# Routed expert answers: weighed on the way out and summed in DRAM by adding scatters, in place of two rows per token that a later stage weighs and adds

## The chip, the cores and the metric

The kernel runs on one core of one Trainium2 chip. Its time is device microseconds for one whole execution; the time of the kernel before is the median of three runs, 2754.31 us (2748.04 to 2757.7). The profile is one execution of the same program; TensorE is PE, VectorE DVE, ScalarE ACT, GpSimd POOL, SyncE SP. SPq and POOLq are the engines' instruction queues, and "DMA to landing" is the time from a transfer's issue to its arrival.

## What is computed

Two macaron layers over 16 sequences of 512 tokens with 128 features. The change lies in the second layer's mixtures of experts, which stand on both sides of a gated linear attention:

```python
x = x + 0.5 * _L0_ffn_ref(_layernorm(x), ...)      # low-rank mixture
x = x + _L0_attn_ref(_layernorm(x), ...)           # causal attention
x = x + 0.5 * _L0_ffn_ref(_layernorm(x), ...)
x = x + 0.5 * _L1_ffn_ref(_layernorm(x), ...)      # "ffn1a"
x = x + _L1_attn_ref(_layernorm(x), ...)           # "gla", a scan over tokens
x = x + 0.5 * _L1_ffn_ref(_layernorm(x), ...)      # "ffn1b"

def _L1_ffn_ref(u, ...):                           # 2 shared experts, 8 routed
    h_s = _experts_mlp(u, shared weights).sum(axis=-2)
    scores = jax.nn.sigmoid(u @ centroids)
    gpk, i_topk = jax.lax.top_k(scores, 2)
    gk = gpk / scores.sum(axis=-1, keepdims=True)
    routed_topk = the answers of the two chosen experts
    h_r = (gk[..., None] * routed_topk).sum(axis=-2)
    return u + h_s + h_r
```

## The kernel before

The tokens live in SBUF as `m.x`, 64 tiles of 128 tokens by 128 features. Six sub-layers run one after the other. `expert_stage` is called twice, as ffn1a and as ffn1b, and does its work in units.

**Shared units.** The first 32 units are 16 items of 512 tokens by two shared experts. Beside them the routing is worked out: the two best experts of each token and their weights `gk`. Each token's normalised row goes twice into the DRAM tensor `slots`, grouped by expert, by indirect DMAs of POOL (`scatter`, L1279). A row of `slots`, a "line", has 132 columns: 128 features, the token's number (column D), the expert of its second choice (D + 1) and two unused ones. `residual` then adds the shared answers to `m.x` and signals `x_done`.

**Routed blocks.** Then come 39 blocks of 512 lines, each of one expert. For block j:

- SP loads its lines (`lines_of`, L1220, 264 KB, four buffers) and the weights of block j (`weights_of`, L1211, 1 MB, three buffers). The weight load of block j waits for `yT_ready` of block j - 3, and stands in SP's queue behind the lines of block j.
- PE turns the lines (L1406), does the matrices up and down (L1445 to L1462), and turns the answer back into rows.
- DVE (`targets`) works out the DRAM row to which each answer goes, `out_row`: a token's number, plus 8192 where this expert is its second choice. `split` prepares the halves of the matrices' inputs.
- ACT does, in this order for each unit, the four activations `gelu`, `rows_out` of block j - 2 (L1360, PSUM to the row buffer `y_rows`, of which there are three), `evacuate` of block j - 1 (L1354, which signals `yT_ready`) and `turned` of block j + 2 (L1327).
- POOL scatters the 512 rows of 512 bytes with four indirect DMAs (`answer`, L1290).

What holds POOL and ACT back is written out by hand:

```python
def answer(j):                                   # POOL
    pool.wait_ge(row_ready, j + 1)
    pool.wait_ge(target_ready, j + 1)
    for t in range(G): pool.indirect_dma_start(out=ex.answers[:, :], ...)
def rows_out(j):                                 # ACT
    act.wait_ge(outT_psum, S + j + 1)
    if j >= ROW_RING:
        act.wait_ge(answered[j % ROW_RING], (j // ROW_RING) * G * 16)
```

So an answer's landing is waited for when its row buffer is filled again, three blocks later. After the last block SP waits for all landings.

**Where the answers are used.** `answers` has two rows for each token. In the scan stage `gla`, for each of the 16 sequences, SP loads both sets (two loads of 256 KB), ACT weighs them by `gk` (`weigh_answers`, L1915, eight instructions), POOL adds them to `m.x` (`add_answers`, L1846 and L1848), and only then the layer norm of that sequence may run (L2036). It does so one sequence ahead of the scan; the last two turns of the loop have nothing more to load. In ffn1b's tail SP loads 16 pieces of 512 KB, DVE does 128 weighed adds (`add_answers`, L1672), and SP stores eight pieces of `m.x` to `out` (L1251, L1261).

## Time and profile before

| What | Value |
|---|---|
| time, median of three runs | 2754.31 us |
| profiled execution, first to last instruction | 2751.6 us |
| PE busy | 2275.7 us, 83% |
| DVE busy | 1961.6 us, 71% |
| ACT busy | 1449.9 us, 53% |
| POOL busy | 1262.5 us, 46% |
| moved by DMA | 222.37 MB, 81 GB/s over the span |
| read from and written to DRAM | 136.75 MB and 57.32 MB |

By the windows of the trace the stretch from 1260 to 1486 us holds ffn1a's shared units, 1486 to 1760 its routed blocks, 1760 to 2190 the scan stage, 2190 to 2422 and 2422 to 2696 the same two parts of ffn1b, and 2696 to 2752 the tail. In the tail DVE is busy for 34.9 of 56 us and the DMA engines move 225 GB/s; TensorE does nothing.

How to read it: a busy share is an average over stages with different limits, so it names no bound by itself. Whether a piece of work matters is read in its own stretch, from the wait that ends last there.

### The profile page before, as it was taken

To read this page: it belongs to the slowest core of one execution; us is meant where nothing else is said; L and a number is where in the kernel's file an instruction comes from. 1 tells how busy PE (TensorE), PEld (TensorE's weight loads), DVE (VectorE), ACT (ScalarE), POOL (GpSimd) and SP (SyncE) were. 2 spreads that over 40 slices of the span, in tenths; PEclk is the share of its full clock that TensorE was granted. 3 is DMA by queue.
4 is the path that set the end of the run, shared out by engine and by line. 5 is a ranking of instruction groups with operands and counts; after the bars stand their busy time and mean duration, and the time that the engine had idled before them with its cause. 6 is when DMAs were issued, how large, how long until landed. Compare 5 with 4: busy or idle time off the path is not lost. (4 is left out here: it accounts for less than half of the span.)

```text
span 2751.6 us, 50793 instructions
## 1 busy us (share of the span) xinstructions
PE 2275.7 (83%) x14828; PEld 1676.2 (61%) x14828; DVE 1961.6 (71%) x5225; ACT 1449.9 (53%) x2918; POOL 1262.5 (46%) x1094
## 2 busy tenths in 40 slices
PE   6568999899898996868997999479988799799990
PEld 5535555555555554757776777367777677677770
DVE  6666676676766665769885777368887888676775
ACT  4204454555555554666765666345453777466660
POOL 3342221231222122626874555457775387645551
PEclk8758999999999998888998999789999889899995
DMA  2022122212211222520124666310100111356656
GB/s 67 15 34 38 25 35 31 33 25 37 37 25 30 36 33 51 173 74 28 42 77 169 222 221 214 105 31 23 30 15 0 40 39 46 132 184 217 212 201 184
DMA packets 140590, 222.37 MB, mean 81 GB/s; under 512 B 21326, under 2 KB 100992, under 8 KB 129883
## 3 DMA queue, kind: packets, MB, share of 16 engines
q1 hardware_dynamic: 122203, 185.46, 25.1%
q0 software_dynamic: 18176, 34.14, 3.7%
q8 instruction: 127, 2.08, 0.3%
q14 instruction: 84, 0.69, 0.1%
HBM read 136.75 MB, written 57.32 MB: 71 GB/s over the span
## 5 line engine op out<-in xcount | busy, mean ns | idle before, releaser
L955 DVE TENSOR_REDUCE attn_rowmax<-psum 128x1 f32<-128x512 f32 (+3 forms) x748 | 457.2, 637 | 260.9 <-PE psum L796 258.0
L740 ACT ACTIVATE attn_probs<-psum 128x512 f32<-128x512 f32 (+1 forms) x704 | 384.8, 560 | 463.1 <-PE psum L859 453.1
L794 PE MATMUL psum<-attn_ks,attn_qs 72*128 72x512 bf16 (+3 forms) x1088 | 312.8, 323 | 32.4 <-DVE attn_rowmax L955 26.3
L857 PE MATMUL psum<-attn_qs,attn_ks 75*128 75x512 bf16 (+3 forms) x1024 | 289.7, 315 | 31.8 <-issue 19.3
L796 PE MATMUL psum<-attn_mask_qk,attn_ident_b 128*128 128x128 bf16 x1088 | 223.6, 231 | 0.0
L1290 POOL DMA_INDIRECT experts_answers<-ffn1b_y_rows,ffn1b_out_row x156 | 155.8, 999 | 141.9 <-ACT ffn1b_y_rows L1360 104.1
L1290 POOL DMA_INDIRECT experts_answers<-ffn1a_y_rows,ffn1a_out_row x156 | 156.9, 1006 | 139.6 <-ACT ffn1a_y_rows L1360 99.7
L655 POOL TENSOR_TENSOR attn_rstd<-attn_var_eps,minus_half 128x4 f32<-128x4 f32 x18 | 18.4, 1019 | 421.5 <-DVE attn_var_eps L932 421.5
L859 PE MATMUL psum<-attn_mask_kq,attn_ident_b 128*128 128x128 bf16 x1024 | 206.1, 226 | 0.0
L794 PEld LDWEIGHTS psum<-attn_ks,attn_qs 72*128 72x128 bf16 x1088 | 112.3, 103 | 134.6 <-DVE attn_rowmax L955 82.4
L1658 DVE TENSOR_TENSOR ffn1a_hl<-ffn1a_h,ffn1a_hh 128x1024 fp32r<-128x1024 f32 x142 | 174.0, 1225 | 10.9 <-issue 0.4
L1658 DVE TENSOR_TENSOR ffn1b_hl<-ffn1b_h,ffn1b_hh 128x1024 fp32r<-128x1024 f32 x142 | 174.1, 1226 | 10.6
L1862 POOL TENSOR_TENSOR gla_state<-gla_state,gla_qT 128x512 f32<-128x512 f32 x128 | 160.9, 1279 | 39.1 <-DVE gla_state L2097 38.3
L1279 POOL DMA_INDIRECT experts_slots<-ffn1b_xs,ffn1b_rows x128 | 153.7, 1201 | 38.5 <-issue 38.2
L1279 POOL DMA_INDIRECT experts_slots<-ffn1a_xs,ffn1a_rows x128 | 153.6, 1200 | 38.5 <-issue 38.5
L857 PEld LDWEIGHTS psum<-attn_qs,attn_ks 75*128 75x128 bf16 x1024 | 103.8, 101 | 104.4 <-issue 43.6
L2097 DVE TENSOR_TENSOR_SCAN gla_state<-psum,gla_pT 128x512 f32<-128x512 f32 x128 | 149.0, 1204 | 8.9 <-ACT gla_pT L1901 5.8
L874 PE MATMUL psum<-attn_probs,attn_v_aug 128*32 128x512 f32 (+3 forms) x2048 | 151.1, 435 | 5.0 <-ACT attn_probs L740 5.0
L665 POOL TENSOR_TENSOR attn_qparts<-attn_q_rot,attn_q_rot_sin 128x512 bf16<-128x512 f32 x18 | 22.8, 1264 | 265.0 <-DVE attn_q_rot_sin L949 248.2
L1980 PEld LDWEIGHTS psum<-gla_w_orep,gla_state 128*128 128x128 f32 x1088 | 131.8, 195 | 13.4 <-issue 7.7
L1980 PE MATMUL psum<-gla_w_orep,gla_state 128*128 128x128 f32 x1088 | 135.0, 278 | 4.1 <-POOL gla_state L1862 4.1
L1656 DVE CAST ffn1b_hh<-ffn1b_h 128x1024 fp32r<-128x1024 f32 x142 | 100.0, 704 | 49.5 <-ACT ffn1b_h L1334 49.5
(425 smaller groups left out, 6433.2 us busy)
## 6 DMA issues: line engine op xcount, KB each, us to landing
ffn1a_w_ring<-experts_packed SPq DMA_DIRECT2D x39, 1026.5 KB, 5.1
ffn1b_w_ring<-experts_packed SPq DMA_DIRECT2D x39, 1026.5 KB, 5.1
attn_qs<-attn_qparts SPq DMA_DIRECT2D x216, 64.0 KB
attn_ks<-attn_kparts SPq DMA_DIRECT2D x216, 64.0 KB
ffn1a_x_in<-experts_slots SPq DMA_DIRECT2D x39, 264.0 KB, 4.8
ffn1b_x_in<-experts_slots SPq DMA_DIRECT2D x39, 264.0 KB, 4.8
gla_answers<-experts_answers SPq DMA_DIRECT2D x32, 256.0 KB, 3.0
ffn1b_h<-experts_answers SPq DMA_DIRECT2D x16, 512.0 KB, 5.5
```

The costliest lines, as they stand in the source:

```text
L740: act.activation(probs[:, slot_of(j), 0:n], ps_exp[j % 2][:, 0:n], ACT.Exp, scale=SCALE).then_inc(exp_ready, 1)
L794: pe.matmul(out, qs[k][0:K_QK, 4 * g + hh, qt * P:(qt + 1) * P], ks[k][0:K_QK, 4 * g + hh, 0:n_keys], start=True, stop=False)
L796: last = pe.matmul(out[:, qt * P:n_keys], ident_b[:, :], mask_qk[:, :], start=False, stop=True)
L857: pe.matmul(out, ks[k][:, 4 * g + hh, kt * P:(kt + 1) * P], qs[k][:, 4 * g + hh, kt * P:N], start=True, stop=False)
L859: last = pe.matmul(out[:, 0:P], ident_b[:, :], mask_kq[:, :], start=False, stop=True)
L874: last = pe.matmul(ps_o[g % 2][32 * hh:32 * hh + 32, kt * P:N], v_aug[k][:, kt, 4 * g + hh, :], probs[:, slot_of(g * RING + f), at:at + n] ...
L955: dve.tensor_reduce(rowmax[:, NT - 1 - w, h:h + len(heads)], score_bank(n, j)[:, 0:len(heads) * width_of(w)].rearrange("p (a c) -> p a c", ...
L1279: pool.indirect_dma_start(out=ex.slots[:, :], out_offset=bass.IndirectOffsetOnAxis(ap=rows[:, g, k, at:at + 1], axis=0), in_=xs[:, r % XS_ ...
L1290: pool.indirect_dma_start(out=ex.answers[:, :], out_offset=bass.IndirectOffsetOnAxis(ap=out_row[:, j % OUT_RING, t:t + 1], axis=0), in_=y_ ...
L1658: dve.tensor_tensor(hl[:, u % 2, cs, :], h[:, u % 2, cs, :], hh[:, u % 2, cs, :].bitcast(F32), ALU.subtract).then_inc(split_ready, 1)
L1862: pool.tensor_tensor(state[k][:, v, :], state[k][:, v, :], qT[k][:, :], ALU.mult).then_inc(term_ready, 1)
L1980: last = pe.matmul(ps_o[:, t, :], state[1 - k][:, v, t * P:(t + 1) * P], w_orep[:, v, :] if v < DH else w_o[:, :], start=(v == 0), stop=(v ...
```

## The change

- The DRAM tensor `answers` (2 x 8192 rows) becomes `sums` (8192 rows and 512 that nobody reads). SP writes `m.x` into it as the base, 16 stores of 256 KB per stage, each after the `x_done` of its item: 12 ahead of the routed part, 4 between the lines and the weights of block 3. They signal `based`.
- `gk` travels in the two unused columns of a line. `targets` takes from them the `weight` of each row for this block's expert, and `rows_out` multiplies by it: four instructions of 128 by 128, each with its scale, in place of one of 128 by 512.
- `answer` scatters with an addition in DRAM. Both rows of a token now go to one row of `sums`. Each block's answers wait until all of the block before have landed; the first waits for `based`. Lines that belong to no token go to the 512 unread rows, where before they were out of bounds and dropped.
- The scan stage loads `m.x` from `sums`, one load of 256 KB per sequence, and its layer norm waits for that load; weighing and adding are gone from ACT and POOL there. Its loops run without a special last turn.
- ffn1b's output is eight copies of 512 KB from `sums` to `out`, DRAM to DRAM.

```diff
+                def base_of(i):
+                    sp.wait_ge(x_done, i + 1)
+                    sp.dma_start(base_view[:, i * G:(i + 1) * G, :], x_tiles(i)).then_inc(based, 16)
+
+                for i in range(S - 4):
+                    base_of(i)
                 sp.wait_ge(jump_ready, 1)
...
                 for j in range(BLOCKS):
                     lines_of(j)
+                    if j == W_RING:
+                        for i in range(S - 4, S):
+                            base_of(i)
                     if j >= W_RING:
                         weights_of(j)
...
-                    answers_of(0)
-                    answers_of(1)
-                    for q in range(TILES // PASS):
-                        sp.wait_ge(answers_used, q + 1)
-                        if q + 2 < TILES // PASS:
-                            answers_of(q + 2)
-                        sp.dma_start(out_view[:, q * PASS:(q + 1) * PASS, :],
...
+                    for q in range(PIECES):
+                        sp.dma_start(flat[q * size:(q + 1) * size].rearrange("(p n) -> p n", p=P),
+                                     sums[q * size:(q + 1) * size].rearrange("(p n) -> p n", p=P)).then_inc(stored, 16)
...
                 def answer(j):
+                    if j == 0:
+                        pool.wait_ge(based, 16 * S)
+                    else:
+                        pool.wait_ge(answered[(j - 1) % ROW_RING], ((j - 1) // ROW_RING + 1) * G * 16)
                     pool.wait_ge(row_ready, j + 1)
                     pool.wait_ge(target_ready, j + 1)
                     for t in range(G):
                         pool.indirect_dma_start(
-                            out=ex.answers[:, :],
+                            out=ex.sums[:, :],
                             out_offset=bass.IndirectOffsetOnAxis(ap=out_row[:, j % OUT_RING, t:t + 1], axis=0),
                             in_=y_rows[:, j % ROW_RING, t, :], in_offset=None,
-                            bounds_check=2 * ex.TOKENS - 1, oob_is_err=False
+                            bounds_check=ex.TOKENS + ex.BLOCK - 1, compute_op=ALU.add
                         ).then_inc(answered[j % ROW_RING], 16)
...
-                    act.activation(y_rows[:, j % ROW_RING, :, :], tiles(ps_out), ACT.Copy).then_inc(row_ready, 1)
+                    act.wait_ge(target_ready, j + 1)
+                    for t in range(G):
+                        last = act.activation(y_rows[:, j % ROW_RING, t, :], tiles(ps_out)[:, t, :], ACT.Copy,
+                                              scale=weight[:, j % OUT_RING, t:t + 1])
+                    last.then_inc(row_ready, 1)
...
+                        dve.tensor_copy(xs[:, r % XS_RING, :, D + 2:D + 4], gk[:, half, :])
...
-                    dve.tensor_scalar(target[:, 0, :], lines[:, :, D + 1], expert_at[:, j:j + 1], float(ex.TOKENS),
-                                      ALU.is_equal, ALU.mult)
...
+                    for k, op in enumerate((ALU.not_equal, ALU.is_equal)):
+                        dve.scalar_tensor_tensor(out=share[:, k, :], in0=lines[:, :, D + 1], scalar=expert_at[:, j:j + 1],
+                                                 in1=lines[:, :, D + 2 + k], op0=op, op1=ALU.mult)
...
+                    dve.tensor_tensor(weight[:, j % OUT_RING, :], share[:, 0, :], share[:, 1, :], ALU.add)
...
-            for s in range(NB):
-                if s >= 2:
-                    sp.wait_ge(x_ready, s - 1)
-                for k in range(2):
...
+            for s in range(NB + 2):
+                if s >= X_SEMS:
+                    sp.wait_ge(x_in[s % X_SEMS], s // X_SEMS * 16)
+                at = min(s, NB - 1) * SEQ
+                sp.dma_start(x_of[:, m.first + s * NT:m.first + (s + 1) * NT, :],
+                             ex.sums[at:at + SEQ, :].rearrange("(t p) d -> p t d", p=P)
+                             ).then_inc(x_in[s % X_SEMS], 16)
```

The first place is POOL's queue at the start of ffn1a's routed part, before; a scatter into `experts_slots` is one of tokens, one into `experts_answers` one of answers, and a row with x3 stands for three more of the same block.

```order
L1279 DMA experts_slots<-ffn1a_xs,ffn1a_rows 70144x132 [waits ffn1a_rows_ready]
L1279 DMA experts_slots<-ffn1a_xs,ffn1a_rows 70144x132 x15
L1290 DMA experts_answers<-ffn1a_y_rows,ffn1a_out_row 16384x128 [waits ffn1a_target_ready,ffn1a_row_ready]
L1290 DMA experts_answers<-ffn1a_y_rows,ffn1a_out_row 16384x128 x3
L1290 DMA experts_answers<-ffn1a_y_rows,ffn1a_out_row 16384x128 [waits ffn1a_target_ready,ffn1a_row_ready]
L1290 DMA experts_answers<-ffn1a_y_rows,ffn1a_out_row 16384x128 x3
```

The same place now (`answered0` to `answered2` count the landings of the three row buffers):

```order
L1278 DMA experts_slots<-ffn1a_xs,ffn1a_rows 70144x132 x15
L1293 DMA experts_sums<-ffn1a_y_rows,ffn1a_out_row 8704x128 [waits ffn1a_target_ready,ffn1a_row_ready,ffn1a_based]
L1293 DMA experts_sums<-ffn1a_y_rows,ffn1a_out_row 8704x128 x3
L1293 DMA experts_sums<-ffn1a_y_rows,ffn1a_out_row 8704x128 [waits ffn1a_target_ready,ffn1a_row_ready,ffn1a_answered0]
L1293 DMA experts_sums<-ffn1a_y_rows,ffn1a_out_row 8704x128 x3
L1293 DMA experts_sums<-ffn1a_y_rows,ffn1a_out_row 8704x128 [waits ffn1a_target_ready,ffn1a_row_ready,ffn1a_answered1]
L1293 DMA experts_sums<-ffn1a_y_rows,ffn1a_out_row 8704x128 x3
```

The scatters stand where they stood and are as many; the first of each block has one wait more, on the landings of the block before or, for the first block, on the base.

The second place is ACT's queue over one routed block, before; `h` is the activation of a block's middle layer, `y_rows` the row buffer, `yT` the answer before it is turned, `xTh` the next input.

```order
L1334 ACTIVATE ffn1a_h<-psum,ffn1a_w_ring 128x512 [waits ffn1a_split_ready,ffn1a_h_psum]
L1334 ACTIVATE ffn1a_h<-psum,ffn1a_w_ring 128x512 [waits ffn1a_h_psum]
L1360 ACTIVATE ffn1a_y_rows<-psum 128x512 [waits ffn1a_answered2,ffn1a_outT_psum]
L1354 ACTIVATE ffn1a_yT<-psum,ffn1a_w_ring 128x512 [waits ffn1a_outT_psum,ffn1a_y_psum]
L1327 ACTIVATE ffn1a_xTh<-psum 128x512 [waits ffn1a_h_psum,ffn1a_inT_psum]
```

And now:

```order
L1337 ACTIVATE ffn1a_h<-psum,ffn1a_w_ring 128x512 [waits ffn1a_split_ready,ffn1a_h_psum]
L1337 ACTIVATE ffn1a_h<-psum,ffn1a_w_ring 128x512 [waits ffn1a_h_psum]
L1365 ACTIVATE ffn1a_y_rows<-psum,ffn1a_weight 128x128 [waits ffn1a_target_ready,ffn1a_answered2,ffn1a_outT_psum]
L1365 ACTIVATE ffn1a_y_rows<-psum,ffn1a_weight 128x128 x3
L1357 ACTIVATE ffn1a_yT<-psum,ffn1a_w_ring 128x512 [waits ffn1a_outT_psum,ffn1a_y_psum]
L1330 ACTIVATE ffn1a_xTh<-psum 128x512 [waits ffn1a_h_psum,ffn1a_inT_psum]
```

One instruction became four in the same place, and waits for the block's targets too; its wait on the row buffer was there already.

The third place is the end of SP's queue, ffn1b's tail, before (`h` is the SBUF buffer that the answers are loaded into there):

```order
L1251 DMA ffn1b_h<-experts_answers 128x8x128 x2
L1261 DMA out<-x 128x8x128
L1251 DMA ffn1b_h<-experts_answers 128x8x128 x2
L1261 DMA out<-x 128x8x128 x3
L1199 UNCONDITIONAL_BRANCH
```

And now:

```order
L1218 TENSOR_LOAD ffn1b_jump
L1218 ISA x2
L1219 ISA
L1219 DMA ffn1b_x_in<-experts_slots 128x528
L1209 TENSOR_LOAD ffn1b_jump
L1209 ISA x2
L1210 ISA
L1210 DMA ffn1b_w_ring<-experts_packed 128x2053
L1260 DMA out<-experts_sums 16x8192 x8
L1198 UNCONDITIONAL_BRANCH
```

Loads and stores in turn became eight copies in a row, straight behind the last block's transfers.

## Rows read from the trace of the kernel before

**Rows 1.** Stretches: length; PE, PEld, DVE, ACT, POOL busy; PEclk, DMA share, GB/s.

```profile
1300.00:1400.00 100.00, 92.35 (x472) 75.35 (x471) 84.31 (x310) 77.97 (x140) 81.08 (x67) 0.93 0.13 43
...
1487.00:1737.00 250.00, 232.60 (x1121) 182.57 (x1120) 177.55 (x317) 157.74 (x245) 140.64 (x141) 1.00 0.65 219
```

**Rows 2.** Groups of TensorE, 1487 to 1737: busy, mean ns | idle before, releaser.

```profile
L1406 PE MATMUL psum<-ident,ffn1a_x_in 128*128 128x128 f32 x140 | 22.7, 285 | 17.4 <-DMA ffn1a_x_in<-experts_slots 17.3
```

**Rows 3.** The scatters of answers of both stages: ns min/median/max, first and last start.

```profile
L1290 POOL DMA_INDIRECT experts_answers<-ffn1a_y_rows,ffn1a_out_row x156: 967/974/1877, 1486.5 to 1757.1; - x156
L1290 POOL DMA_INDIRECT experts_answers<-ffn1b_y_rows,ffn1b_out_row x156: 967/974/1598, 2422.1 to 2694.0; - x156
```

**Rows 4.** One block in order of time: start, us, engine, line, [idle before].

```profile
1565.39 0.97 POOL L1290 DMA_INDIRECT experts_answers<-ffn1a_y_rows,ffn1a_out_row  x1 [2.44 <-ACT ffn1a_y_rows L1360]
...
1566.67 0.69 ACT L1354 ACTIVATE ffn1a_yT<-psum,ffn1a_w_ring 128x512 f32<-128x512 f32 x1 [2.05 <-PE psum L1462]
...
1567.34 0.16 DVE L1647 TENSOR_TENSOR ffn1a_out_row<-ffn1a_target 128x4 uint32<-128x4 f32 x1
...
1568.11 0.34 SPq L1211 DMA_DIRECT2D ffn1a_w_ring<-experts_packed  x1
...
1569.22 0.97 POOL L1290 DMA_INDIRECT experts_answers<-ffn1a_y_rows,ffn1a_out_row  x1 [0.30 <-issue]
...
1570.97 0.59 ACT L1360 ACTIVATE ffn1a_y_rows<-psum 128x512 f32<-128x512 f32 x1
...
1572.33 1.13 POOL L1290 DMA_INDIRECT experts_answers<-ffn1a_y_rows,ffn1a_out_row  x1 [2.13 <-ACT ffn1a_y_rows L1360]
```

**Rows 5.** Landings after issue of the scatters of 1565.39, 1569.22 and 1576.35.

```profile
DMA to landing us min/median/max: 2.2/2.2/2.2
...
DMA to landing us min/median/max: 5.3/5.3/5.3
...
DMA to landing us min/median/max: 4.5/4.5/4.5
```

**Rows 6.** Chain that ended last, where the tail begins: start, us, what.

```profile
2693.98 2.08 DMA experts_answers<-ffn1b_y_rows,ffn1b_out_row
...
2696.20 0.39 SPq L1251
```

**Rows 7.** Start of the scan stage in order of time.

```profile
1775.35 4.78 ACT L1915 ACTIVATE gla_answers<-gla_answers,experts_gk 128x128 f32<-128x128 f32 x16 [24.74 <-DMA gla_answers<-experts_answers]
...
1780.58 0.87 DVE L2036 BATCH_NORM_STATS2 gla_stats<-x 128x6 f32<-128x128 f32 x4 [14.23 <-POOL x L1848]
```

**Rows 8.** DMA queues and issues, 1487 to 1737: KB each, us to landing.

```profile
q0 software_dynamic: 4416, 8.32, 9.7%
...
ffn1a_w_ring<-experts_packed SPq DMA_DIRECT2D x35, 1026.5 KB, 5.1
```

**Rows 9.** DMA issues of the whole program, the shortest load.

```profile
ffn0b_w_zg<-in_gate_T SPq DMA_DIRECT2D x1, 5.0 KB, 1.8
```

**Rows 10.** The page's costliest groups: the scatter of tokens.

```profile
L1279 POOL DMA_INDIRECT experts_slots<-ffn1a_xs,ffn1a_rows x128 | 153.6, 1200 | 38.5 <-issue 38.5
```

**Rows 11.** TensorE, first turn of each sequence's softmax in the scan stage.

```profile
1901.61 0.33 PE L1968 MATMUL psum<-ident,gla_qf 128*128 128x128 f32 x1 [0.92 <-ACT gla_qf L1895]
...
2077.16 0.33 PE L1968 MATMUL psum<-ident,gla_qf 128*128 128x128 f32 x1 [0.59 <-ACT gla_qf L1895]
...
2095.23 0.27 PE L1968 MATMUL psum<-ident,gla_qf 128*128 128x128 f32 x1
...
2114.69 0.27 PE L1968 MATMUL psum<-ident,gla_qf 128*128 128x128 f32 x1
```

**Rows 12.** TensorE in order of time, 2525 to 2530.

```profile
2525.13 0.93 PE L1406 MATMUL psum<-ident,ffn1b_x_in 128*128 128x128 f32 x4 [2.26 <-DMA ffn1b_x_in<-experts_slots]
...
2526.28 0.63 PE L1446 MATMUL psum<-ffn1b_xTl,ffn1b_w_ring 128*128 128x512 f32 x1
...
2529.29 0.39 PE L1445 MATMUL psum<-ffn1b_xTh,ffn1b_w_ring 128*128 128x512 f32 x1
```

More of the change, by code:

```diff
@@ L1665, in residual @@
                                              op1=ALU.add).then_inc(x_done, 1)
-                def add_answers(q):
-                    dve.wait_ge(answers_in[q % 2], 32 * (q // 2 + 1))
-                    for k in range(2):
-                        for t in range(PASS):
-                            x = m.x[:, m.first + q * PASS + t, :]
-                            last = dve.scalar_tensor_tensor(out=x, in0=answers[:, q % 2, k, t, :],
-                                                            scalar=gk[:, q * PASS + t, k:k + 1], in1=x, op0=ALU.mult,
-                                                            op1=ALU.add)
-                        if k == 0:
-                            dve.drain()
-                    last.then_inc(answers_used, 1)
                 for r in range(3):
@@ L1717, in _ @@
                             low_input(S + j + 2)
-                if out is not None:
-                    for q in range(TILES // PASS):
-                        add_answers(q)
         retire(nc, sems)
@@ L1770, in gla_stage @@
         vT = [sb(f"vT{k}", [P, N]) for k in range(2)]
-        answers = sb("answers", [P, 2, 2, NT, D])
-        idle = sb("idle", [P, 2])
         state = [sb(f"state{k}", [P, TERMS, N]) for k in range(2)]
         weights_in = sem("weights_in")
-        answers_in = [sem(f"answers_in{k}") for k in range(2)]
-        weighed = sem("weighed")
-        x_ready = sem("x_ready")
+        x_in = [sem(f"x_in{k}") for k in range(X_SEMS)]
         var_ready = sem("var_ready")
@@ L1841, in low_part, with sequence @@
                                    ALU.subtract).then_inc(dv_low_ready, 1)
-            def add_answers(b, s):
-                pool.wait_ge(weighed, s + 1)
-                x = x_of[:, bass.ds(s * NT + m.first, NT), :]
-                pool.tensor_tensor(x, x, answers[:, b, 0, :, :], ALU.add)
-                pool.drain()
-                pool.tensor_tensor(x, x, answers[:, b, 1, :, :], ALU.add).then_inc(x_ready, 1)
-            def sequence(i, k, more):
+            def sequence(i, k):
                 for v in range(DH):
@@ L1928, in _, with sequence @@
             turn_qp(0, 1)
-            def sequence(i, k, more):
+            def sequence(i, k):
                 nxt = i * 2 + (k + 2)
-                if more:
-                    weigh_answers(k, nxt, i + 2)
                 turn(1 - k, nxt)
@@ L1938, in sequence @@
                 turn_qp(1 - k, nxt)
-            with act.Fori(0, BODIES - 1) as i:
+            with act.Fori(0, BODIES) as i:
                 for k in range(2):
-                    sequence(i, k, True)
-            for k in range(2):
-                sequence(BODIES - 1, k, False)
+                    sequence(i, k)
         @block.tensor
@@ L2032, in _, with layer_norm @@
         def _(dve):
-            def layer_norm(tile, count):
-                dve.wait_ge(x_ready, count)
+            def layer_norm(tile, count, loaded, uses):
+                dve.wait_ge(loaded, uses * 16)
                 for t in range(NT):
```

73 lines of the change are left out of this document (23 added, 50 removed).

## The prediction

> **What bounds the kernel now.** I read the stretches first. In both routed stretches (39 blocks each) TensorE is busy for 233 of 250 us at a granted clock of 1.00, the top of its two levels, and the DMA engines for 65% [rows 1]. So a block takes what TensorE needs, with one visible leak: its wait for the next block's lines, 17.4 us in that stretch, the only idle time of note among its groups [rows 2]. The first answers of the first routed stage go out at 1486.5, the last at 1757.1; in the second it is 2422.1 and 2694.0 [rows 3]. With each last landing (2.08 us in the second, at a time when no weights or lines move [rows 6]) the stages take 272.7 and 274.0 us from first answer to last answer landed, 546.7 together.
>
> Then I read one block in order of time [rows 4]. POOL starts the four scatters of a block at 1565.39, the fourth at 1569.22 (3.83 later), and the next block's at 1572.33: POOL needs 5 us of 7 and then idles 2.13 us, for ACT's rows. SP sends 1 MB of weights at 1568.11, 2.72 us after the first scatter, and such a load takes 5.1 us to land [rows 8]. The single landings are what matters here [rows 5]. The first scatter lands 2.2 us after its issue; the fourth, issued 1.1 us behind the weights, only after 5.3, at 1574.5, when the weights have landed too, and the next block's fourth, at 1576.35, after 4.5. Today nobody waits for that before three blocks later, when the row buffer is used again.
>
> **The change, part by part.**
>
> *The chain of answers.* The adds to one row must not overlap, so answer(j) waits until all four scatters of block j-1 have landed. Queued behind that wait on POOL is nothing but the next answers. But ACT's rows_out(j+3) waits for answer(j) through the three row buffers, and behind it in ACT's queue stand evacuate (which releases SP's weight load) and the next block's input. So once a lap of this chain is longer than a block, it sets the period of everything. A lap, from first issue to first issue, is: three more issues, 3.83; landing of the fourth, 5.3 or 4.5 [rows 4, 5], so 9.1 and 8.5 after the first issue, mean 8.8; then the way from landing to POOL's next issue. No row shows POOL released by a DMA. SP needs 0.14 us for it (2696.06 to 2696.20) [rows 6], POOL after ACT's last write 0.77 (1571.56 to 1572.33) [rows 4]; I take 0.4.
>
> That chain moves the weight load too. After a landing, ACT runs rows_out, now four pieces: the weighing in the scan stage gives 0.30 us a piece (16 in 4.78) [rows 7], so 1.2 in place of 0.59. Then evacuate, 0.69, then 0.75 until SP's issue (1567.36 to 1568.11) [rows 4]. That is 2.64 after the landing, or 2.24 after POOL's new first issue, 0.4 earlier than today's 2.72. The fourth scatter is still issued behind the weights and lands with them, so at 8.4 in place of 8.8. Lap without any price for adding: 8.4 + 0.4 = 8.8 us. Today 35 weight loads go out in 250 us [rows 8], so a block takes about 7.15.
>
> *The price of adding* has no row. Below: nothing, if the old row is fetched while the scatter waits behind the weights. A gain is excluded, since nothing is taken away from the scatter. Above: one whole read from DRAM in series, 1.8 us, the shortest load's landing [rows 9]. Between them: the scatters' packets take 9.7% of 250 us, over 35 blocks 0.69 us of all engines per block [rows 8]; if each add reads as much again, that is what is added in a queue that is already the wait. I take 0.7, nearest to the loaded row. The lap is then 9.5 us. The issue itself I leave at 0.97; the dearer of the two existing scatters averages 1.20 [rows 10], which bounds it at +0.7 for the three issues before the fourth.
>
> The Trainium skill, "DMA: Bandwidth & Descriptors", section "Anatomy of one DMA — SWDGE (gpsimd) path", gives a GpSimd DMA as about 2.0 us plus its bytes at 436 GB/s, an estimate of 2.15 us for 64 KB. The light row, 2.2, agrees; the fourth scatter's 5.3 and 4.5 do not, and they are the ones in the chain. By the page the lap would be 3.83 + 2.15 + 0.4 = 6.4 us and would hide behind 7.15.
>
> How many laps are loaded: weights of block 38 go out behind the landing of answer(31), so answers 0 to 32 have weights beside them, 33 laps at 9.5; the six after them cost 3.83 + 2.1 + 0.4 + 0.7 = 7.0, the very last 6.6 to its landing. Stage: 33 x 9.5 + 5 x 7.0 + 6.6 = 355 us, two stages 710 against 546.7: **+163**. TensorE then idles over 2 us per block and may lose its clock: after 2.26 us of idleness its matmuls took 0.63 us in place of 0.39, and 4 us later 0.39 again [rows 12]. A spell like that costs a lap less than 2 us, and TensorE's slack per lap is 2.5, so I put nothing on it.
>
> *The tail.* Today from SP's first load of answers at 2696.20 to the end at 2751.6 is 55.4 us [rows 6]: loads, 128 weighings on DVE, stores. Now the 4 MB go from DRAM to DRAM in eight copies of 512 KB. No row has such a copy. Weights give 1 MB in 5.1 us [rows 8], 20.4 if four ran one after the other; taking off three landings of 2.1 leaves 14. Reading and writing DRAM at once could double it, 27. I take 18, near the row: **-37** (-28 to -41).
>
> *The scan stage.* The first layer norm starts at 1780.58, 5.2 us after the answers are in at 1775.35 (ACT's 16 weighings, POOL's two adds) [rows 7]; now it starts when x is loaded, one transfer in place of two, so **-5.5** (-4 to -7). In the steady part I look for nothing, though ACT and POOL are relieved in each sequence. The kernel already has sequences without adds, the last two. From 1901.61 to 2077.16 nine sequences with adds take 175.55, 19.51 each; the one without from 2095.23 to 2114.69 takes 19.46 [rows 11]. So nothing is gained per sequence; the one short step between the two kinds (18.07) exists today and moves to the front.
>
> *The rest.* Sixteen base stores of 256 KB per stage lie in a stretch where the DMA engines are 13% busy [rows 1], the last four behind SP's wait for x_done, ahead of a weight load that waits longer itself. Without that cover 4 MB more would move, some 18 us as in the tail. DVE has 16 more small copies per stage at about 0.16 each [rows 4], 2.6 if all count; I take **+3** for both stages (0 to 6). Shares and weight in targets replace instructions of equal length.
>
> Sum: 2751.6 + 163 - 37 - 5.5 + 3 = 2875 against the profiled execution's 2751.6; the median of the runs shown is 2.7 above that, so **2878** as a time.
>
> **Rivals.** *The wait hides* (faster). If the fourth scatter finds the queues free, as in the light rows, a lap is at most 7.0 and blocks stay at 7.15: 33 x 7.15 + 35 + 6.6 = 277.6, +8.5 for two stages, and the total is 2751.6 + 8.5 - 37 - 5.5 + 3 + 2.7 = 2723. For it: the 2.1 us landings, and POOL's 2.13 us of idleness; the skill's formula, above, would have it so. Against: weights and lines fill the queues for 6.2 of 7 us and four scatters spread over 3.8, so one always meets them, and the weights start a fixed way behind the landing. It decides where the stages' loss equals the 39.5 saved: with a lap T and light laps 2.5 shorter, 39 T - 15.4 - 273.4 = 19.8, T = 7.9, a last landing 7.5 us after the first issue.
>
> *Adding costs much more*: an issue at 1.20 and a whole read in series, with 0.77 on the way: 8.4 + 0.77 + 1.8 + 0.7 = 11.7, light 9.2: 33 x 11.7 + 46 + 8.4 = 440, two stages +334, with a tail of -28, -4 and +6 about 3060. Nothing in the trace speaks for or against.
>
> *The clock falls and stays* at 1.2 GHz, the lower level: TensorE's 233 us for 35 blocks [rows 1], 6.6 each, would double to 13.3, 39 x 13.3 = 519, two stages +491, at most 3205. Against: in a lap with 6.6 us of work idleness is not long, and the clock came back within 4 us [rows 12].
>
> **How the numbers follow.** The chain bounds: 0.80; hidden 0.08; much dearer adds 0.09; clock 0.03. Low end of the first: no price for adding and nothing on the way: 8.4 and 5.9: 33 x 8.4 + 30 + 5.9 = 313, +79, with -41 and -7: 2785. High end: 0.77 on the way and a full 1.8: 11.0, light 8.5: 363 + 42.5 + 7.7 = 413, +280, -28, -4, +6: 3008. So 2785 to 3010. A measurement of this kernel tells 0.3% (8 us) from no change. Faster 0.10 (hidden, and 0.02 for a chain that bounds at a lap under 7.9), same 0.02, slower 0.88.
>
> **What would show it.** In the changed profile: POOL's first scatter of a block idle until the earlier scatter's DMA, some 4 to 5 us; first issues 9.5 us apart and 7 at the end; ACT waiting at rows_out; TensorE at 70% in the routed stretches, its wait ended by ACT; the out copies done in 18 us; scan sequences still at 19.5. A lap near 7.15, or the fourth landing at 2.2, makes me wrong.

## The result

The changed kernel takes 2994.66 us (median of four runs, 2987.4 to 2999.76) against 2751.64 beside it: a ratio of 1.088 (1.0852 to 1.0911). The forecast was slower, at 2878 with a range of 2785 to 3010. The direction holds, and so does the chain as the bound, but the loss is 243 us by the medians where 124 were forecast. Ratios and their intervals, here and below, leave out slow executions; there is only one, of 4425.23 us, among the six of the version `weighed_pairs` at the end.

The profiled execution spans 2992.6 us, 241.0 more than before. These are its scatters and the waits ahead of them, which answer to [rows 3]:

```profile
L1293 POOL DMA_INDIRECT experts_sums<-ffn1a_y_rows,ffn1a_out_row x156: 1547/1594/2342, 1488.5 to 1901.1; - x156
L1293 POOL DMA_INDIRECT experts_sums<-ffn1b_y_rows,ffn1b_out_row x156: 1545/1598/2356, 2560.1 to 2969.6; - x156
its engine sat idle before it (us, times) until:
  DMA experts_sums<-ffn1a_y_rows,ffn1a_out_row: 95.5, 35
```

With a last landing of 3.3 us the stages take 415.9 and 412.8 us, 828.7 together, 282 more than before (forecast: 163 more). The rest came nearly as forecast: the tail runs from 2972.9 to 2992.6, 19.7 us in place of 55.4 (about -36; forecast -37), and the scan stage's first layer norm starts 14.1 us after the last answer landed, in place of 21.4 (-7.3; forecast -5.5). Start of the scan stage, DVE, and the eight copies on SP's queue:

```profile
1918.49 0.88 DVE L1995 BATCH_NORM_STATS2 gla_stats<-x 128x6 f32<-128x128 f32 x4 [7.57 <-DMA x<-experts_sums]
```

```profile
2973.07 5.28 SPq L1260 DMA_DIRECT2D out<-experts_sums  x8
```

In the steady part of the scan 13 sequences take 252.77 us, 19.44 each, against 19.51 [rows 11]: nothing, as forecast.

```profile
1979.29 0.27 PE L1927 MATMUL psum<-ident,gla_qf 128*128 128x128 f32 x1
...
2232.06 0.27 PE L1927 MATMUL psum<-ident,gla_qf 128*128 128x128 f32 x1
```

**One lap of the chain.** One block of POOL in order of time, against [rows 4]:

```profile
1591.28 1.55 POOL L1293 DMA_INDIRECT experts_sums<-ffn1a_y_rows,ffn1a_out_row  x1 [2.71 <-DMA experts_sums<-ffn1a_y_rows,ffn1a_out_row]
1593.13 1.71 POOL L1293 DMA_INDIRECT experts_sums<-ffn1a_y_rows,ffn1a_out_row  x1 [0.30 <-issue]
1595.15 2.34 POOL L1293 DMA_INDIRECT experts_sums<-ffn1a_y_rows,ffn1a_out_row  x1 [0.31 <-issue]
1597.79 1.59 POOL L1293 DMA_INDIRECT experts_sums<-ffn1a_y_rows,ffn1a_out_row  x1 [0.30 <-issue]
1601.87 1.55 POOL L1293 DMA_INDIRECT experts_sums<-ffn1a_y_rows,ffn1a_out_row  x1 [2.49 <-DMA experts_sums<-ffn1a_y_rows,ffn1a_out_row]
```

The landings of the third and of the fourth, from issue to arrival:

```profile
DMA to landing us min/median/max: 5.1/5.1/5.1
...
DMA to landing us min/median/max: 3.3/3.3/3.3
```

The fourth scatter goes out 6.51 us after the first, where 3.83 was forecast; it lands 3.3 after its issue, not with the weights; and the next block's first goes out 0.75 after that landing. 6.51 + 3.3 + 0.75 = 10.6 us, and so it stays, within a few tenths for most, from block 3 to block 31 (median 10.62 in both stages). The last laps, without weights or lines, take 9.64, of which 5.56 are issues.

TensorE over the stretch, which answers to [rows 1], and its wait for lines, to [rows 2]:

```profile
1560.00:1810.00 250.00, 191.34 (x760) 148.09 (x758) 120.76 (x235) 108.25 (x236) 168.69 (x95) 0.84 0.64 150
```

```profile
L1413 PE MATMUL psum<-ident,ffn1a_x_in 128*128 128x128 f32 x92 | 19.3, 345 | 57.8 <-DMA ffn1a_x_in<-experts_slots 57.8
```

It is busy for 77%, at a mean granted clock of 0.84, between its two levels of 1.2 and 2.4 GHz. In the block from 1597 on it waits 2.01 us for lines; from 1600.7 to 1604.3 the granted clock is 0.53 and a matmul takes 0.63 us, from 1604.3 to 1608 it is 1.00 and the same matmul takes 0.39.

```profile
1597.31 0.40 PE L1469 MATMUL psum<-ffn1a_hh,ffn1a_w_ring 128*128 128x512 f32 x1
...
1599.72 0.66 PE L1413 MATMUL psum<-ident,ffn1a_x_in 128*128 128x128 f32 x4 [2.01 <-DMA ffn1a_x_in<-experts_slots]
...
1600.70 0.63 PE L1454 MATMUL psum<-ffn1a_xTh,ffn1a_w_ring 128*128 128x512 f32 x1
...
1604.32 0.39 PE L1454 MATMUL psum<-ffn1a_xTh,ffn1a_w_ring 128*128 128x512 f32 x1
```

The wait that ends last for TensorE is that for the next lines, as before, 57.8 us in place of 17.4 [rows 2]. That wait is only where the chain reaches TensorE: the answers' landing holds ACT's rows_out (L1365, 5.96 us here), that holds evacuate (L1357), this the weights (L1210), and the lines (L1219) stand in SP's queue behind them.

```profile
1591.61 0.71 ACT L1357 ACTIVATE ffn1a_yT<-psum,ffn1a_w_ring 128x512 f32<-128x512 f32 x1
...
1593.07 0.34 SPq L1210 DMA_DIRECT2D ffn1a_w_ring<-experts_packed  x1
...
1594.24 0.34 SPq L1219 DMA_DIRECT2D ffn1a_x_in<-experts_slots  x1
...
1601.19 1.14 ACT L1365 ACTIVATE ffn1a_y_rows<-psum,ffn1a_weight 128x128 f32<-128x128 f32 x4 [5.96 <-DMA experts_sums<-ffn1a_y_rows,ffn1a_out_row]
```

The DMA engines are as busy as before (0.64 and 0.65) while they move 150 in place of 219 GB/s.

### The profile page after: what moved, and what is told of

It is laid out like the page before. It is cut to its first block and busy times, and to the rows that moved or that the text cites. A ratio compares the mean times of both kernels' runs of the same rounds, so it can differ in the third digit from the quotient of the medians.

```text
span 2992.6 us, 50463 instructions
## 1 busy us (share of the span) xinstructions
PE 2353.5 (79%) x14828; PEld 1735.9 (58%) x14828; DVE 1930.3 (65%) x5207; ACT 1428.9 (48%) x3024; POOL 1457.4 (49%) x1060
## 3 DMA queue, kind: packets, MB, share of 16 engines
q0 software_dynamic: 53120, 37.79, 8.9%
## 5 line engine op out<-in xcount | busy, mean ns | idle before, releaser
L1293 POOL DMA_INDIRECT experts_sums<-ffn1a_y_rows,ffn1a_out_row x156 | 273.9, 1756 | 164.9 <-DMA experts_sums<-ffn1a_y_rows,ffn1a_out_row 95.5
L1293 POOL DMA_INDIRECT experts_sums<-ffn1b_y_rows,ffn1b_out_row x156 | 273.2, 1751 | 162.6 <-DMA experts_sums<-ffn1b_y_rows,ffn1b_out_row 92.7
L1548 DVE TENSOR_TENSOR ffn1a_xTl<-psum,ffn1a_xTh 128x512 fp32r<-128x512 f32 x55 | 37.9, 689 | 166.7 <-ACT ffn1a_xTh L1330 166.7
L1548 DVE TENSOR_TENSOR ffn1b_xTl<-psum,ffn1b_xTh 128x512 fp32r<-128x512 f32 x55 | 37.9, 689 | 162.9 <-ACT ffn1b_xTh L1330 162.9
L1365 ACT ACTIVATE ffn1a_y_rows<-psum,ffn1a_weight 128x128 f32<-128x128 f32 x156 | 44.5, 368 | 203.8 <-issue 150.3
```

What stands on the lines that cost most here:

```text
L1293: pool.indirect_dma_start(out=ex.sums[:, :], out_offset=bass.IndirectOffsetOnAxis(ap=out_row[:, j % OUT_RING, t:t + 1], axis=0), in_=y_row ...
```

## The experiments

The change puts two things on the answers: each scatter adds, and each block waits for the one before. Four kernels separate them: with and without the addition, with and without the wait.

One caution for small differences. The sub-layer behind the attention starts between 1079 and 1092 us in the fourteen profiles, although its code and all the code ahead of it are the same in every kernel. So a difference of some ten us between two times need not come from the edit; where it matters I give the two routed stages, from first answer to last landing, summed: 547 us before, 829 after.

**The wait without the addition.**

```diff
-                            bounds_check=ex.TOKENS + ex.BLOCK - 1, compute_op=ALU.add
+                            bounds_check=ex.TOKENS + ex.BLOCK - 1
```

> The changed kernel with plain scatters in place of adding ones; the wait of each block's answers for the landings of the block before stays (a row of the sums then holds only the last answer). It prices the addition apart from the wait. Theory: the addition is what makes the issue dear (1.85 to 2.6 us from issue to issue) and the landing 3.3 us; without it three issues take 3.9, the fourth lands with the weights some 8.6 us after the first issue, and with 0.75 on the way a loaded lap is about 9.4, a light one 6.7: 33 x 9.4 + 6 x 6.7 = 350 us a stage, about 2860 in all. Rival one, the wait alone is the price and adding costs nothing: laps stay at 10.6, 2990. Rival two, plain landings are no longer met by the weights: laps are hidden behind 7.15, about 2715.

Measured: 2841.96 us, a ratio of 1.0335 (1.0302 to 1.0368). POOL over one of its laps:

```profile
1588.64 0.97 POOL L1293 DMA_INDIRECT experts_sums<-ffn1a_y_rows,ffn1a_out_row  x1 [3.58 <-DMA experts_sums<-ffn1a_y_rows,ffn1a_out_row]
1589.92 0.97 POOL L1293 DMA_INDIRECT experts_sums<-ffn1a_y_rows,ffn1a_out_row  x1 [0.30 <-issue]
1591.20 1.08 POOL L1293 DMA_INDIRECT experts_sums<-ffn1a_y_rows,ffn1a_out_row  x1 [0.30 <-issue]
1592.58 1.72 POOL L1293 DMA_INDIRECT experts_sums<-ffn1a_y_rows,ffn1a_out_row  x1 [0.31 <-issue]
1597.48 0.97 POOL L1293 DMA_INDIRECT experts_sums<-ffn1a_y_rows,ffn1a_out_row  x1 [3.17 <-DMA experts_sums<-ffn1a_y_rows,ffn1a_out_row]
```

Three issues take 3.94, the fourth lands 4.13 later, and the way is 0.77: 8.84, the median of the loaded laps too (8.85 and 8.80 in the two stages). The theory's 9.4 was too long, since the fourth lands 8.1 us after the first issue and not 8.6, and the time is 18 us under its 2860; both rivals fail. The prediction had 8.8 for a lap without a price for adding, but partly by luck: it had the landing at 8.4 and the way at 0.4, two errors of some 0.35 that cancel. The addition is worth 1.8 us of the 10.6; in the light laps it is 2.8 (9.64 against 6.86).

**The addition without the wait,** and **neither of them.** Three tensors of sums take turns, so that a row is never added to by neighbouring blocks; the second kernel has the edit above as well.

```diff
-                    else:
-                        pool.wait_ge(answered[(j - 1) % ROW_RING], ((j - 1) // ROW_RING + 1) * G * 16)
...
-                            out=ex.sums[:, :],
+                            out=ex.rings[j % 3][:, :],
```

> The changed kernel with adding scatters that go in turn into three sums, so that no block waits for the landings of the one before (only the first sums are read later, so two thirds of the answers are left out of the output). It prices the wait apart from the addition. Theory: POOL then issues four adds without a break, 1.85 + 2.0 + 2.6 + 1.9 = 8.4 us a block where weights move and 7.4 where not, which is still more than the 7.15 that a block needs: 33 x 8.4 + 6 x 7.4 = 322 us a stage, about 2805 in all. Rival: the dear issues are only another face of the wait, the block falls back to 7.15 and the time to about 2715.

> Neither the addition nor the wait: plain scatters in turn into three sums (the output then lacks most of the answers). What is left of the change is the base stores, the weighing on the way out, the scan stage that loads finished rows, and the output as a copy. Theory: routed stages fall back to 273 us, the scan stage keeps its 7 us, the tail its 36: about 2710. Rival: the base stores, the four smaller activations and DVE's added work cost something in the routed stages themselves: each 1 us per block would show as 78 us, and the time stays over 2750.

Measured: 2784.38 us with the addition (1.0132, 1.0105 to 1.016), 2714.72 with neither (0.9869, 0.9839 to 0.9899; the theory had 2710). In the first POOL hardly waits once the stage runs; in the last laps it issues a scatter every 1.85 us without a break, 7.41 us for four:

```profile
1769.23 1.55 POOL L1293 DMA_INDIRECT experts_more<-ffn1a_y_rows,ffn1a_out_row  x1 [0.30 <-issue]
1771.08 1.55 POOL L1293 DMA_INDIRECT experts_sums<-ffn1a_y_rows,ffn1a_out_row  x1 [0.30 <-issue]
1772.93 1.55 POOL L1293 DMA_INDIRECT experts_sums<-ffn1a_y_rows,ffn1a_out_row  x1 [0.30 <-issue]
1774.78 1.55 POOL L1293 DMA_INDIRECT experts_sums<-ffn1a_y_rows,ffn1a_out_row  x1 [0.30 <-issue]
1776.63 1.55 POOL L1293 DMA_INDIRECT experts_sums<-ffn1a_y_rows,ffn1a_out_row  x1 [0.30 <-issue]
```

That alone is more than the 7.15 of a block, so POOL becomes the bound even without the wait. With weights and lines beside it a lap is 7.8 us (median), less than the 8.4 of the theory, and the time is 21 us under its 2805.

The two routed stages together take 559 us with neither, 621 with the addition, 676 with the wait and 829 with both. So the addition alone costs 62, the wait 117, both 270: 90 more than their sum. Without the wait the dearer issues first fill time in which POOL was idle (2.13 us of a block in [rows 4]) and lie beside the landings of other blocks; in the chain everything stands in one row. The version with neither also shows that the rest of the change is worth 31 us (2714.72 against 2745.34 beside it; 36 by the ratio), where the prediction's -37, -5.5 and +3 make 39.5. Its second stage takes 274.9 us, as before, its first 283.9, with three blocks of 9.3 to 12.0 us whose cause stays open.

**What holds the issue up.** A scatter that adds needs 1.55 us of POOL where a plain one needs 0.97. In the loaded laps the second and third of a block need 1.71 and 2.34. Two things run beside them: the weights' load, and DVE's split of the activations. One was taken away in each of these.

```diff
+                    cols = 4 * HID + 5 if j < W_RING else 128
-                    sp.dma_start(w_ring[:, j % W_RING, 0:4 * HID + 5].bitcast(F32),
-                                 ex.packed[bass.ds(e + E_S, 1), :, 0:4 * HID + 5].rearrange("e p n -> p (e n)")
+                    sp.dma_start(w_ring[:, j % W_RING, 0:cols].bitcast(F32),
+                                 ex.packed[bass.ds(e + E_S, 1), :, 0:cols].rearrange("e p n -> p (e n)")
```

> The changed kernel, but of the 1 MB of weights of a block only 128 columns are loaded after the third block (so most blocks use wrong weights). It takes the load from the queues and leaves addition and wait. Theory: the third and fourth issue, 2.0 and 2.6 us behind the one before, fall to 1.85, so all laps are as the last six are today, 9.65: 39 x 9.65 = 376 us a stage, the first blocks lose their 14 us laps too, and the time is about 2910. Rival: the slow issues come from DVE working beside them, not from the weights; laps stay near 10.6 and the time near 2980. Second rival: the chain was the weights all along, and the block falls back to 7.15.

Measured: 2978.2 us (1.0833, 1.0803 to 1.0862), laps of 10.6: the theory missed, the first rival has it. The three issues still take 6.51, the fourth still lands 3.3 us later; the weights do not hold the issue up at all. One part of the theory holds: the second and third lap of the first stage, 14.2 and 14.0 us in the changed kernel, are 10.9 and 11.0 here. In the changed kernel the fourth scatter of these two blocks lands after 7.0 and 6.8 us, here after 4.0 and 3.8, so there the weights are met.

```diff
+                        n = N if u < SHARED else 32
-                        dve.tensor_copy(hh[:, u % 2, cs, :], h[:, u % 2, cs, :])
+                        dve.tensor_copy(hh[:, u % 2, cs, 0:n], h[:, u % 2, cs, 0:n])
...
-                        dve.tensor_tensor(hl[:, u % 2, cs, :], h[:, u % 2, cs, :], hh[:, u % 2, cs, :].bitcast(F32),
+                        dve.tensor_tensor(hl[:, u % 2, cs, 0:n], h[:, u % 2, cs, 0:n], hh[:, u % 2, cs, 0:n].bitcast(F32),
```

> The changed kernel, but in the routed blocks DVE's split of the activations (its cast and its subtraction, 128 x 1024 each) is done on 32 of every 512 columns only, so that most of the values are stale. It tests what makes the second and third scatter of a block be issued 2.0 and 2.6 us behind the one before, where the last six blocks show 1.85 throughout. Theory: GpSimd's issuing of an adding scatter is held up while DVE runs those instructions; without them all gaps are 1.85, laps 9.65, and two stages lose some 2 x 33 x 0.95 = 63 us: about 2930. Rival: it is POOL's own queue or the lines' load; laps stay at 10.6 and the time near 2990.

> As the run before, but only the subtraction is narrowed and the cast stays whole. Theory: the subtraction, which reads two operands from SBUF, is what holds the issue up: the gap of 2.6 falls to about 2.0, laps to 10.0, the time to about 2950. Rival: the cast does it, too: the gaps change little, and the time stays over 2970.

Measured: 2967.66 us with both narrowed (1.0788, 1.0741 to 1.0834) and 2957.9 with the subtraction alone (1.0752, 1.0708 to 1.0796). The issues behaved as the theory said: with both narrowed the gaps are 1.85, with the subtraction alone the second scatter keeps its 1.71 and the third falls from 2.34 to 1.55. POOL and DVE of the latter:

```profile
1609.49 1.71 POOL L1293 DMA_INDIRECT experts_sums<-ffn1a_y_rows,ffn1a_out_row  x1 [0.30 <-issue]
1611.50 1.55 POOL L1293 DMA_INDIRECT experts_sums<-ffn1a_y_rows,ffn1a_out_row  x1 [0.30 <-issue]
```

```profile
1610.42 0.69 DVE L1665 CAST ffn1a_hh<-ffn1a_h 128x1024 fp32r<-128x1024 f32 x1 [0.53 <-ACT ffn1a_h L1337]
1611.19 0.22 DVE L1667 TENSOR_TENSOR ffn1a_hl<-ffn1a_h,ffn1a_hh 128x64 fp32r<-128x64 f32 x1
1611.87 0.69 DVE L1665 CAST ffn1a_hh<-ffn1a_h 128x1024 fp32r<-128x1024 f32 x1 [0.46 <-ACT ffn1a_h L1337]
```

A cast runs beside both scatters and only the second is longer for it. There the cast ends at 1611.11, 0.07 us past the 1.55 that the scatter would take; the third, with a whole cast in its first 1.06 us, takes 1.55. So what counts is which moment of the scatter DVE's instruction covers. In the changed kernel's block above a subtraction is on when the third scatter starts:

```profile
1594.83 1.23 DVE L1666 TENSOR_TENSOR ffn1a_hl<-ffn1a_h,ffn1a_hh 128x1024 fp32r<-128x1024 f32 x1
```

It ends at 1596.06, 0.91 us into that scatter, which takes 0.79 longer. In the changed kernel 67 scatters start with more than 0.25 us of a subtraction still to run, and the median one is longer by what is left less 0.12. A cast at the start does the same: with the subtraction narrowed eleven scatters start during a cast and take 1.61 to 2.00. In the kernel before only 15 of 312 start with more than 0.25 us of either left.

Narrowing the subtraction alone was forecast to save some 40 us and saved 35 by the ratios; narrowing both was forecast to save 63 and saved 25. The routed stages make the two alike: 803 and 804 us, 25 under the changed kernel. With both narrowed the fourth scatter goes out at 5.56, earlier, and meets the weights: it lands after 4.0 us (median) in place of 3.3, and the lap is 10.3; with the subtraction alone it is 5.72, 3.7 and 10.2. So both were taken away at once, the edits of `small_weights` and `narrow_split` in one kernel:

> The changed kernel with both covers taken away at once: DVE's split is narrowed in the routed blocks as in the run before, and only 128 columns of the weights are loaded after the third block (most of the routed result is wrong). Each alone left laps of 10.3 and 10.6. Theory: each hides behind the other; without DVE's work the fourth scatter goes out at 5.6 and meets the weights (landing 4.1), without the weights it goes out at 6.5 and lands in 3.4; without both it goes out at 5.6 and lands in 3.3, and all laps are as the last six, 9.6: 39 x 9.6 = 374 us a stage, some 30 less than either alone, about 2910. Rival: one of them is enough and something third sets the lap; laps stay above 10.1 and the time above 2950.

Measured: 2913.19 us (1.0607, 1.0578 to 1.0636), laps of 9.62 in the median, the same where weights would move as at the end, stages of 377.2 us both: the theory's 9.6, 374 and 2910. Over both stages that is 74 us less than in the changed kernel, where the small weights alone saved 12 and the narrow split alone 25: each hides behind the other. 5.56 + 3.3 + 0.75 = 9.6 is what is left of the chain with adding scatters when nothing runs beside it.

**Per row or per byte.** Each row was cut to 64 of its 128 columns, and the sums are taken as rows of 64.

```diff
-                            out=ex.sums[:, :],
+                            out=ex.sums.rearrange("t (a d) -> (t a) d", a=2),
...
-                            in_=y_rows[:, j % ROW_RING, t, :], in_offset=None,
+                            in_=y_rows[:, j % ROW_RING, t, 0:D // 2], in_offset=None,
```

> The changed kernel, but each adding scatter carries 64 of the 128 columns of its rows (the sums are wrong then). It tells a price per row from a price per byte. Theory: the price of adding is one packet and one entry of the descriptor list per row, so issue (1.55 us busy, 1.85 from one to the next), landing (3.3) and lap (10.6) stay, and the time stays within 20 us of 2990. Rival: the price is that of the bytes fetched and added; the landing falls by half of what the addition put on it, some 0.3 to 0.5 us a lap, and the issue with it to 1.5: laps 9.3, about 2890.

Measured: 2975.3 us (1.0815, 1.077 to 1.0861); the issues are the same within a nanosecond (1547/1594/2341 against 1547/1594/2342), the light landing is 3.1 us in place of 3.3, the lap 10.46 in place of 10.62. POOL's queue from 1560 to 1760 us (packets, MB, share of 16 engines) in the changed kernel and here:

```profile
q0 software_dynamic: 10823, 4.93, 25.4%
```

```profile
q0 software_dynamic: 10970, 2.50, 19.7%
```

Half the bytes are as many packets (144 a scatter) and 78% of the engines' time. The page of before has 18176 packets in that queue for 568 scatters, 32 each; the page after has 53120, which is 32 for each of the 256 of tokens and 144 for each of the 312 that add. So half the bytes took nothing off the issue and 0.2 us off the lap, of the 1.8 that adding costs, and the time is within the theory's 20 us of 2990: hardly any of the price goes by the byte. That it goes by the row is the likely reading, and not shown, as no run scattered fewer rows at a time.

**What remains worth doing.** The gain of the tail and of the scan stage needs neither addition nor wait, if the weighed rows go out plainly, two per token, side by side in DRAM; tail and scan stage then load runs of 1 KB, and DVE adds in the tail with 16 wide instructions from four buffers.

```diff
-                        for k in range(2):
-                            at = k * ex.TOKENS + q * PASS * P
...
+                        at = 2 * q * PASS * P
+                        sp.dma_start(answers[q % BUFS],
+                                     ex.answers[at:at + 2 * PASS * P, :].rearrange("(t p k) d -> p t k d", p=P, k=2)
+                                     ).then_inc(answers_in[q % BUFS], 16)
...
+                    for k in range(2):
+                        last = dve.tensor_tensor(x, x, answers[q % BUFS][:, :, k, :], ALU.add)
```

> The kernel before with the part of the change that needs neither addition nor wait: rows are weighed on the way out (four activations, weights carried in the lines) and scattered plainly, two rows per token as before but side by side, so that the tail and the scan stage load runs of 1 KB; ACT's weighing in the scan stage is gone, and DVE adds in the tail with 16 wide instructions and four buffers in place of 128 and two. The whole result is computed. Theory: blocks stay at 7.15, the scan stage starts 4 us earlier, and the tail, which moves 12 MB, falls from 55 to some 45 us: 2735 against 2748. Rival: the tail is bound by its bytes alone and stays at 55, and the four activations cost something in each block: no gain, or 10 us slower.

Measured: 2731.49 us, a ratio of 0.992 (0.9892 to 0.9949). The tail takes 42.4 us in place of 55.4, at a DMA share of 0.94 and 300 GB/s against 0.83 and 225 in the tail before; the stages take 278.0 and 278.7 us, 5 us more each, where the theory had them unchanged. From the last answer of the first stage to the first of the second it is 653.6 us in place of 662.8. These three make 12 us; the other 9 of the profile's 21 are there already at the end of the code that is the same: the sub-layer behind the attention starts at 1078.7 us in place of 1088.1.

```profile
2688.00:2730.00 42.00, 0.00 (x0) 0.00 (x0) 19.61 (x16) 0.00 (x0) 0.00 (x0) 0.50 0.94 300
```

One more version puts ACT's evacuation ahead of the weighing, and then both ran again side by side:

> The kernel with rows weighed on the way out and scattered plainly in pairs, and on ACT each block's evacuation of the answer (which releases the load of weights) put ahead of the four weighing activations of the block before it, where it stood behind them. The whole result is computed. Theory: weights and with them the next lines are issued up to 1.1 us earlier in each block; the stages, 5 us longer than in the kernel before, come back to 273 or a little under, and the time is 10 to 20 us under the 2731 of the version without it. Rival: TensorE then waits for the bank that the weighing empties, and the time stays or grows.

> The version with rows weighed on the way out, scattered plainly in pairs, a second time, now on the same chip as the version with ACT's order exchanged. In the profiles of the two the stages add up to 12 and 20 us under the kernel before, but the stretch ahead of the first answer, in which the kernels are alike, took 1477 and 1490 us, against 1486 before. Theory: that difference comes with the run; timed side by side this version is some 12 us under the kernel before, 2733 to 2738. Rival: it belongs to the kernel, and this one stays 20 us under.

> The version with ACT's evacuation ahead of the weighing, a second time, on the same chip as the one without it. Theory: 8 us under that one, as its routed stages are (274 against 278.5 each), some 20 us under the kernel before. Rival: it stays within 6 us of the kernel before, and its earlier start of the weights is paid elsewhere.

Measured: the exchange 2738.74 (0.9978, 0.9961 to 0.9994) and again 2742.82 (0.9979, 0.996 to 0.9998); without it 2735.34 the second time (0.9951, 0.9929 to 0.9973). So the version in pairs beats the kernel before by 0.5%, the 12 us that its own parts add up to; the 0.8% of its first round did not come again; for the pairs the theory of the last round holds (11.5 us under the kernel before), for the exchange the rival both times. The shorter stages that spoke for the exchange (273.7 and 274.2 in its first profile) did not come again: from first to last issue its first stage takes 271.6 us in one profile and 280.2 in the other, against 276.0 and 276.8 in pairs. Part of the difference in time lies ahead of all this: the sub-layer behind the attention starts at 1079 and 1080 us in the two profiles in pairs, and at 1087 and 1086 in the two with the exchange. Why stays open.

## Why the prediction was right, and where it missed

- **The chain bounds: right.** First issues of a block follow the landing of the block before, the period of everything is that lap, and the wait that takes TensorE's time arises there. The run without it and without the addition gives the stages back but for 12 us (559 against 547).
- **The lap of 9.5: too short, and mainly by one step.** "I take 0.7" for the addition, with "The issue itself I leave at 0.97", is what failed. The addition costs 1.8 us a loaded lap and 2.8 a light one, and most of it is POOL's time, where I looked for it in the queue and in a second read: 1.55 us in place of 0.97 for each scatter, and another 0.95 per block while DVE splits (6.51 in place of 5.56), a matter of the new lap's phase rather than of adding. The bound of +0.7 for dearer issues, from the scatter of tokens [rows 10], was too low: the three issues went from 3.83 to 6.51, +2.7. In a light lap 1.7 of the 2.8 are issues and 1.1 the landing.
- **The landing of the fourth: the other way.** I had it land with the weights, 4.6 us after its issue; since it goes out at 6.5, the weights of the block land 1.0 us after its issue (at 1598.8), and it lands in 3.3. From 9.5 the sum goes +2.7 for the issues, -1.3 for this landing, -0.7 for the separate price that is now within them, and +0.35 for the way on: 10.6. A slip in the working is smaller: the fourth's landing moves by 2.72 - 2.24 = 0.48, not 0.4.
- **Landing to next issue:** 0.75, where I took 0.4; the bound of 0.77, from POOL's wait for ACT [rows 4], was the better row.
- **The first laps:** the 33 loaded laps of the first stage take 10.86 on the mean, since the second and third take 14.2 and 14.0, which I did not see coming; there the fourth scatter does land with the weights and lines, 7 us after its issue. 33 x 1.36 + 5 x 2.65 + 2.3 = 60 us in the first stage; the second, at 412.8 against 355, adds 58. Together that is the distance from 710 to 829.
- **Inside the range partly by luck.** The high end stood for a whole read in series, 1.8 us a lap, with issues at 0.97. The lap came out within 0.4 us of that end's 11.0, but by dearer issues, which the range did not hold.
- **Tail, scan, rest:** -36 against -37, -7 against -5.5, and some 2 us for the rest against 3. The steady scan gained nothing, as [rows 11] had it.
- **The light landing.** The adding scatters at the end of a stage land in 3.3 us, the plain ones of the first experiment in 2.3, before in 2.1. By the Trainium skill, "DMA: Bandwidth & Descriptors", section "Anatomy of one DMA — SWDGE (gpsimd) path", a GpSimd DMA takes about 2.0 us plus its bytes at 436 GB/s, an estimate of 2.15 us for 64 KB: the plain landings agree, the adding one does not.
- **Signs that I named.** POOL idles 2.5 us ahead of a first scatter, not 4 to 5, because it is busy for longer; TensorE is at 77%, not 70; its wait ends with the lines, not with ACT. ACT does wait at rows_out, 5.96 us in the block shown, and the copies out took 19.7 us where 18 were named. The clock that I had left out of the sum fell, as shown, and cost nothing that shows: the laps are those that POOL's rows add up to.
- **The rivals.** That the wait hides is refuted by the plain chain already, at 1.0335. That adding costs much more came half way (10.6, between 9.5 and 11.7), by the issues rather than the read in series. The clock fell but did not stay at 1.2 GHz: the mean grant is 0.84.

## What to carry to other kernels

A scatter that adds is paid for three times: in the issuing engine's time, the same for rows of 256 and of 512 bytes; in its landing; and in the order between scatters that it forces. Before summing in DRAM, multiply the number of scatters by the dearer issue and compare with the period of the loop: here 4 x 1.85 was over 7.15, and even without the wait the time stayed 1.3% over the kernel before. And when a wait is put on the path, reckon the lap anew: which transfers stand beside its last piece changes with the lap itself.

## What the runs showed of the hardware

- Whether a scatter is held up by DVE depends on what DVE runs, and when. A scatter that starts during the subtraction or the cast takes longer by what is left of it less some 0.12 us (2.34 us with 0.91 left); DVE's third large instruction, L1548, which takes one of its inputs from PSUM, is on at the start of 57 scatters in the run with the narrow split, and they take at most 0.02 longer. The Trainium skill, "SBUF — State Buffer", section "Who interferes with whom", says that a DVE instruction with two SBUF inputs contends with a GpSimd instruction that reads SBUF, and not with one that only writes. The subtraction has two such inputs; narrowing it took the third scatter from 2.34 to 1.55 us, which agrees for scatters that take their rows from a list in SBUF. Plain scatters are held up too where their phase falls so (1.72 in the plain chain above, where a subtraction is on at the start); the kernel before was spared by its phase, with a median of 0.974 [rows 3].
- An adding scatter is 144 packets where a plain one is 32, and half as many bytes are as many packets.
- The tail moved 12 MB at 225 GB/s in runs of 512 bytes for the loads and at 300 GB/s in runs of 1 KB with four buffers; the longer runs, the four buffers and the wide adds were not separated.
